# Cross-attention pairs: where the value sums and the small jobs stand between the halves

## The edit

In a pair, jobs move from behind the second score to a place between the first score and the second half's maximum products. Both value sums move from behind the first score to the end of the pair; in a pair that has maximum products and no job the first of the two stays between the halves. `TURNS`, VectorE and ScalarE follow the same order. ScalarE's copy of a finished group's sums moves behind the second exponential. One value job of each pass moves by a period, into the pair that has a QS job (27, 59 and 91).

```diff
-V_PERIODS = (19, 21, 23, 25, 26, 35, 39, 44)
+V_PERIODS = (19, 21, 23, 25, 27, 35, 39, 44)

+def turns_of(k):
+    units = [("M", n) for n in units_of(k)]
+    return units[0:2] + aux_of(k) + units[2:4]
-TURNS = [u for k in range(-LEAD, KEND + 3) for u in [("M", n) for n in units_of(k)] + aux_of(k)]
+TURNS = [u for k in range(-LEAD, KEND + 3) for u in turns_of(k)]

 # ScalarE
                 for k in range(K0, KEND + 3):
-                    for s in (2 * k, 2 * k + 1):
-                        ...
-                    if k >= PPG and k % PPG == 0:
-                        ...
+                    exponential(2 * k)
                     for kind, i in aux_of(k):
                         ...
+                    exponential(2 * k + 1)
+                    if k >= PPG and k % PPG == 0:
+                        ...
+                        act.activation(OTs[:, :], ACC[:, 0:L], ACT.Copy).then_inc(s_sums_read, 1)

 # VectorE: reduced(n) holds what stood in the loop over units_of(k)
+                    for n in units[0:2]:
+                        reduced(n)
                     for kind, i in aux_of(k):
                         ...
+                    for n in units[2:4]:
+                        reduced(n)

 # TensorE
                 for k in range(-LEAD, KEND + 3):
-                    units = units_of(k)
-                    for n in units[0:2]:
-                        maximum_unit(n)
-                    if 0 <= k < KEND:
-                        score_start(2 * k)
-                        ...
-                    if 1 <= k <= KEND:
-                        sums(2 * k - 2)
-                        sums(2 * k - 1)
-                    for n in units[2:4]:
-                        maximum_unit(n)
-                    if 0 <= k < KEND:
-                        score_start(2 * k + 1)
-                        ...
-                    for kind, i in aux_of(k):
-                        small_job(kind, i)
+                    units, jobs = units_of(k), aux_of(k)
+                    def half_pair(half):
+                        s = 2 * k + half
+                        for n in units[2 * half:2 * half + 2]:
+                            maximum_unit(n)
+                        if 0 <= k < KEND:
+                            score_start(s)
+                            ...
+                    half_pair(0)
+                    between = 1 <= k <= KEND and units and not jobs
+                    if between:
+                        sums(2 * k - 2)
+                    for kind, i in jobs:
+                        small_job(kind, i)
+                    half_pair(1)
+                    if 1 <= k <= KEND:
+                        if not between:
+                            sums(2 * k - 2)
+                        sums(2 * k - 1)
```

More of the change, by code:

```diff
@@ L611, in _, with exponential @@
             def _(act):
-                for k in range(K0, KEND + 3):
-                    for s in (2 * k, 2 * k + 1):
[L614 to L618, removed]
-                    if k >= PPG and k % PPG == 0:
[L620 to L624, removed]
+                def exponential(s):
+                    if 0 <= s < SPG * NG:
+                        act.wait_ge(s_scores, s + 1)
+                        if s >= 4:
+                            act.wait_ge(s_sums, s - 3)
+                        act.activation(PTs[s % 4], ST[s % 2], ACT.Exp, scale=SCALE).then_inc(s_probs, 1)
+                for k in range(K0, KEND + 3):
+                    exponential(2 * k)
                     for kind, i in aux_of(k):
@@ L650, in _ @@
                             ins.then_inc(s_spare_read, 1)
+                    exponential(2 * k + 1)
+                    if k >= PPG and k % PPG == 0:
+                        g = k // PPG - 1
+                        act.wait_ge(s_sums, SPG * (g + 1))
+                        if g >= 1:
+                            act.wait_ge(s_out_turned, g)
+                        act.activation(OTs[:, :], ACC[:, 0:L], ACT.Copy).then_inc(s_sums_read, 1)
             @block.vector
             def _(dve):
-                for k in range(K0, KEND + 3):
[L655 to L674, removed]
@@ new lines, in reduced @@
+                def reduced(n):
+                    g, u = divmod(n, UPG)
+                    if n >= UPG:
+                        dve.wait_ge(s_max_scores, n + 1)
+                        dve.tensor_reduce(mx[:, g % 2, u % 8, u // 8:u // 8 + 1], max_bank(n), AX.X,
+                                          ALU.max).then_inc(s_max_reduced, 1)
+                    elif n % 2:
+                        dve.wait_ge(s_max_scores, n + 1)
+                        at = (4, 0, 2)[n // 2 % 3]
+                        dve.tensor_reduce(mx[:, 0, u % 8 - 1:u % 8 + 1, u // 8], ps[:, at:at + 2, :], AX.X,
+                                          ALU.max).then_inc(s_max_reduced, 2)
+                    if u == UPG - 1:
+                        dve.wait_ge(s_max_reduced, n + 1)
+                        link_dve(dve.tensor_reduce(nm[:, :], mx[:, g % 2, :, :], AX.X, ALU.max, negate=True))
+                        q = Qg[:, g % 2].rearrange("p a (t m) -> p a t m", t=2)
+                        nm_ = nm.rearrange("p (a t) -> p a t", t=2)
+                        link_dve(dve.tensor_copy(q[:, :, :, SR].bitcast(F32R), nm_))
+                        dve.tensor_tensor(q[:, :, :, SR + 1], nm_, q[:, :, :, SR], ALU.subtract).then_inc(s_max_parts, 1)
@@ L675, in _ @@
+                for k in range(K0, KEND + 3):
+                    units = units_of(k)
+                    for n in units[0:2]:
+                        reduced(n)
                     for kind, i in aux_of(k):
@@ L796, in _ @@
                 for k in range(-LEAD, KEND + 3):
-                    units = units_of(k)
-                    for n in units[0:2]:
-                        maximum_unit(n)
-                    if 0 <= k < KEND:
-                        score_start(2 * k)
-                        for j in (0, 2, 1, 3):
-                            mm = score(2 * k, j)
-                        mm.then_inc(s_scores, 1)
+                    units, jobs = units_of(k), aux_of(k)
[5 more added lines that the diff above has]
+                            score_start(s)
+                            for j in (0, 2, 1, 3):
+                                mm = score(s, j)
+                            mm.then_inc(s_scores, 1)
+                    half_pair(0)
[5 more added lines that the diff above has]
+                    half_pair(1)
                     if 1 <= k <= KEND:
-                        sums(2 * k - 2)
+                        if not between:
+                            sums(2 * k - 2)
                         sums(2 * k - 1)
-                    for n in units[2:4]:
-                        maximum_unit(n)
-                    if 0 <= k < KEND:
-                        score_start(2 * k + 1)
-                        for j in (0, 2, 1, 3):
-                            mm = score(2 * k + 1, j)
-                        mm.then_inc(s_scores, 1)
-                    for kind, i in aux_of(k):
-                        small_job(kind, i)
         qls = small[:, 0:64].rearrange("p (r h) -> p r h", h=H)
```

## The computation

```python
x = x + xattn(layernorm(x), ctx, ctx)   # 16 heads of 16, 256 queries, 4096 keys, batch 2
x = x + attn(layernorm(x))              # local and global linear attention
x = x + ffn(layernorm(x))               # grouped attention, then 8 experts, top 2
# xattn, the part that matters here:
scores = einsum('bhqd,bhkd->bhqk', q @ Wq + bq, k @ Wk + bk) * 0.25
out    = einsum('bhqk,bhkd->bhqd', softmax(scores), v @ Wv + bv)
```

## Baseline

| what | before |
|---|---|
| time, median of three runs | 857.61 us (855.4 to 858.0) |
| profiled execution, its own time | 855.11 us |
| span of the profiled execution | 853.4 us |
| TensorE (PE) matmul busy | 724.5 us, 85% |
| VectorE (DVE) busy | 544.6 us, 64% |
| ScalarE (ACT) busy | 481.2 us, 56% |
| maximum products, L718 | 512, 514 ns each |
| their reductions, L659 | 448, 684 ns each, 81.3 us idle before them |
| exponentials, L618 | 256, 1024 ns each, 103.6 us idle before them |

### One profiled run, no edit

One profiled execution on the slowest core, in us unless ns is written; L12 is line 12 of the kernel. 1 busy time (PEld: TensorE's weight loads), 2 busy tenths in 40 slices (PEclk: granted clock), 3 DMA queues, 4 the chain that ended last, 5 costly groups with the idle time before them and its releaser, 6 DMA issues. The chain is left out here.

```text
span 853.4 us, 15466 instructions
## 1 busy us (share of the span) xinstructions
PE 724.5 (85%) x6192; PEld 455.1 (53%) x6192; DVE 544.6 (64%) x1063; ACT 481.2 (56%) x662; POOL 94.3 (11%) x161
## 2 busy tenths in 40 slices
PE   5798999999999999999998988289997658758984
PEld 3365455565555655556555455255664535447773
DVE  5469687877777777777874018776664668551224
ACT  2222477777776777767677866366555346524221
POOL 0100222003220032200004201200000110110000
PEclk9858699999999999999999999689999769968998
DMA  8759113554235542355420000140000060000000
GB/s 275 102 84 145 26 21 56 75 76 63 38 50 76 75 56 38 57 76 75 58 75 1 2 1 1 35 176 1 2 2 1 1 193 6 14 1 1 1 1 25
DMA packets 23072, 43.93 MB, mean 51 GB/s; under 512 B 8345, under 2 KB 16666, under 8 KB 19926
## 3 DMA queue, kind: packets, MB, share of 16 engines
q1 hardware_dynamic: 22312, 42.56, 28.1%
q10 hardware_dynamic: 690, 0.40, 0.2%
HBM read 17.00 MB, written 0.52 MB: 21 GB/s over the span
## 5 line engine op out<-in xcount | busy, mean ns | idle before, releaser
L659 DVE TENSOR_REDUCE mx<-ps 128x1 f32<-128x512 f32 x448 | 283.7, 684 | 81.3 <-PE ps L718 81.3
L618 ACT ACTIVATE PT<-ps 128x1024 f32<-128x1024 f32 x256 | 260.6, 1024 | 103.6 <-PE ps L736 98.4
L718 PE MATMUL ps<-stack,QSx 48*128 48x512 f32 x512 | 169.1, 514 | 22.2 <-DVE mx L659 16.0
L752 PE MATMUL ps<-PT,Vg 128*32 128x256 f32 x2048 | 140.5, 386 | 5.4 <-ACT PT L618 4.7
L718 PEld LDWEIGHTS ps<-stack,QSx 48*128 48x128 f32 x512 | 69.0, 194 | 125.7 <-DVE mx L659 60.0
L736 PE MATMUL ps<-QTx,stack 50*128 50x256 f32 x1024 | 132.1, 293 | 0.1
L736 PEld LDWEIGHTS ps<-QTx,stack 50*128 50x128 f32 x1024 | 108.3, 188 | 16.4 <-issue 7.7
L752 PEld LDWEIGHTS ps<-PT,Vg 128*32 128x32 f32 x2048 | 52.2, 109 | 49.7 <-ACT PT L618 14.2
L1256 PE MATMUL ps<-identb,big 128*128 128x128 bf16 x464 | 37.5, 233 | 22.9 <-PEq L975 12.5
L1485 DVE TENSOR_REDUCE Qg<-ps 128x2 f32<-128x512 f32 x64 | 41.3, 684 | 15.8 <-PE ps L1288 15.2
L1419 ACT ACTIVATE Vg<-ps 128x1024 bf16<-128x1024 bf16 (+2 forms) x40 | 35.5, 892 | 23.4 <-PE ps L1256 20.8
(11 more groups left out here) (279 smaller groups left out, 906.5 us busy)
## 6 DMA issues: line engine op xcount, KB each, us to landing
stack<-kpt SPq DMA_DIRECT2D x192, 128.0 KB, 4.7
ctxn<-in_ctx_dram SPq DMA_DIRECT2D x8, 512.0 KB, 9.9
ctxT<-in_L_ffn_w_dram SPq DMA_DIRECT2D x8, 512.0 KB, 6.8
big<-in_L_ffn_w_dram SPq DMA_DIRECT2D x8, 512.0 KB, 7.2
kpt<-in_L_attn_Wqkv_w_dram SPq DMA_DIRECT2D x1, 768.0 KB, 5.2
X<-in_x_dram SPq DMA_DIRECT2D x1, 512.0 KB, 4.9
out_dram<-X SPq DMA_DIRECT2D x2, 256.0 KB, 2.2
biases<-in_L_attn_Wqkv_b_dram SPq DMA_DIRECT2D x1, 384.0 KB, 5.4
```

The lines of the kernel that those rows point to most:

```text
L618: act.activation(PTs[s % 4], ST[s % 2], ACT.Exp, scale=SCALE).then_inc(s_probs, 1)
L659: dve.tensor_reduce(mx[:, g % 2, u % 8, u // 8:u // 8 + 1], max_bank(n), AX.X, ALU.max).then_inc(s_max_reduced, 1)
L718: pe.matmul(max_bank(n), QSx[t, g % 2, r // 2, :], stack[t, g % 2, r // 4, 512 * c:512 * c + 512], start=True, stop=True).then_inc(s_max_s ...
L752: mm = pe.matmul(ACC[32 * j:32 * j + 32, 0:L], Vg[:, g % 2, v0:v0 + 32], PTs[s % 4][:, L * j:L * j + L], start=(t == 0), stop=(t == SPG - 1))
```

## Timing with the edit

New time over old: 0.971, so faster.

The changed kernel takes 830.86 us (median of four runs, 828.87 to 835.21) against 856.5 us before (four runs, 854.56 to 858.0): a ratio of 0.971, with a 95% interval of 0.966 to 0.976. The profiled executions differ by 23.2 us (spans of 853.4 and 830.2 us).

What follows compares the result with a forecast made beforehand. The prediction took VectorE and TensorE waiting for each other once a pair in the attention loop as the bound. Savings of 12 us (pairs without a job) and about 3 us (last pairs) went with a forecast of 844 us, from 837 to 851.

Steps and rivals of the forecast that it cites:

- The diagnosis: Attention loop, pairs without a job: both sums in one half make VectorE wait 0.45 us for TensorE in a 2.94 us pair.
- the price of parting the sums: Pairs with maximum products and no job: 1.14 us against 1.07 together, plus one more turn between score and sum; 2.70 us taken.
- floors of 2.48 us (VectorE) and 2.38 us (TensorE): Pairs with maximum products and no job: least time on each engine, TensorE's before the price of parting the sums.
- Its two terms, 12 and 3 us: Savings forecast: 49 pairs without a job times 0.24 us is 12 us; about 16 last pairs give 3 us.
- The last pairs: Pairs without maximum products: most of TensorE's 0.20 us wait for ScalarE before a value sum goes; about 16 pairs, 3 us.
- Pairs with a job: Attention loop, 60 pairs: the change only swaps the halves there, so they stay near 3.54 us.
- the fear that jobs ahead of the second score would hold up the exponentials: Rival: 0.1 us in 60 pairs, with parting costing 0.25 us or more per added turn, gives 863 us; chance of slower 0.04.
- Moving three value jobs into a neighbour's pair: Three pairs lose a job to a neighbour and the joined pair is longer by as much: nil.
- The path: End of the attention loop: all savings count in the kernel's time, as the next stage starts when the loop ends.

## Looking back

### Why the direction was right and the size too small

**The cause.** The kernel got faster because, in pairs without a job, the value sums of one step now stand in each half. Parting alone, put into the kernel before, took it from 854.76 to 837.72 us; taking only the parting out of the changed kernel put it from 830.86 to 850.57 us. The pair fell from 2.94 to 2.51 us, and 45 such pairs make 18.1 of the 23.2 us between the two profiled executions.

**The diagnosis was right.** The prediction said that with both sums in one half VectorE and TensorE wait for each other once a pair, as three banks don't bridge the long half. With both sums in one half the pair takes 2.94 us with full reductions, 2.67 us with the reductions cut to half of the columns, and 2.43 us with 32 of the 512 columns (one run for each cut). One reduction takes 0.68, 0.42 and 0.19 us on average in these three kernels, and the pair less one reduction is 2.24 to 2.26 us in all three. So one reduction a pair stands on the path: the first one behind the sums, whose bank the fourth maximum product behind them waits for. With half of the columns VectorE waited for 3.7 of 8 us, so it is the hand-over of the bank that costs, not VectorE's busy time. No run gave the products a fourth bank.

**The step that failed is the price of parting the sums, and with it the size of the pair after the change.** The prediction set floors of 2.48 us (VectorE) and 2.38 us (TensorE) and then wrote "I take 2.70 us": a price of 0.32 us for parting. Measured was 2.51 us. With reductions of half the columns TensorE takes 2.33 us for a pair with the sums joined, where it waits for no bank, and at most 2.47 us with them parted. So the floor of 2.38 was near, but parting costs TensorE about 0.14 us, less than half of the 0.32. That is what the distances between starts give: the joined sums of the kernel before start at 436.44, and the work behind them 1.00 us later:

```profile
437.44 0.50 PE L718 MATMUL ps<-stack,QSx 48*128 48x512 f32 x2
```

A sum of one step takes 0.57 us to the next start, so two take 1.14 against 1.00 together. The prediction set the 1.14 beside 1.07, which is the length of the joined block and not a distance. The further turn between score and sum that it added on top was not there: with the sums parted and half reductions the starts run 0.57 us from sum to maximum product, 0.33 to score and 0.33 to sum, 1.23 us a half.

VectorE does not set the 2.51 us either. In the kernel before, two reductions in a row take 1.29 us and four 2.48, so each further one adds 0.60 and four a pair are 2.40 us; in the changed kernel they start 0.63 us apart. With half reductions the pair lost only 0.04 us, to 2.47. So the gain of a pair was 0.43 us and not 0.24. There are 48 such pairs after the change, and not the 49 that the prediction counted. Its two terms, 12 and 3 us, taken from 857.6 give 842.6 us; the 844 that it stated leaves 1.4 us without a term.

The Trainium skill states under TensorEngine Tiling (Array Packing), section "Key Properties", that a change of tiling mode drains TensorE. The sums use tiles of 128 rows and 32 columns, the products around them 48 rows on 128 columns, and parting adds two such changes to a pair. The trace does not contradict the rule, and it bounds the price here: whatever the two changes cost lies within the net 0.14 us of the parting.

**The last pairs were sized at 3 us and gave 4.6.** The prediction removed a 0.20 us wait in 16 pairs. From pair 108 to the last copy the time fell from 46.92 to 42.32 us over 20 pairs. The 11 pairs from 116 to 126 fell by 2.1 us, 0.19 each, which is the wait that the prediction saw; the seven from 109 to 115 fell by 2.1 us as well, 0.31 each. With the old order of the last pairs put back into the changed kernel the stretch took 46.97 us again.

**Pairs with a job were expected to stay near 3.54 us, and did**, with two exceptions. Two pairs with a key job (29 and 61) grew from 3.54 to 4.17 us, which cost 1.3 us. And the fear that jobs ahead of the second score would hold up the exponentials by 0.1 us in each of 60 pairs did not come true: the median of the job pairs is 3.54 us in both traces.

**Moving three value jobs into a neighbour's pair was called nil and gave 1.0 us.** A pair freed of its value job fell by 1.02 us, to the new 2.52 us, while the pair that took the job grew by only 0.70 us. With the sums of all pairs of the changed kernel joined again the freed pair took 2.95 us, so the gain comes from the parting.

**The path was right: the next stage starts when the loop ends.** The last copy of the loop comes 21.6 us earlier (501.71 to 480.08) and the end 23.2 us earlier. The remaining 1.6 us lie behind the loop, in code that was not changed. That stretch took 351.2 to 352.9 us in the traces of the experiments, 351.7 before and 350.1 after, and no run told why it varies.

### What to carry to other kernels

When two engines pass work through a few buffers, look at how far apart the producer's pieces stand, not only at the sums of busy time. A long block of other work in the producer's order makes both wait. Cutting it in two and spreading the halves recovered nearly all of the wait here: the pair came down to 2.51 us, 0.04 above TensorE's own time. To see whether the hand-over of buffers is the limit, shorten the consumer's instruction: where the period shrinks by as much as one instruction does, although the consumer has time to spare, it is. Price the cut by distances between starts in the trace, around a short block and around a long one (here 0.57 us twice against 1.00), and don't set a distance beside a length.

### What the runs showed of the hardware

A small VectorE cast waits for GpSimd. At the end of pair 28, VectorE turns the row maxima into the rows that go into the scores. Timeline of the kernel before:

```profile
300.44 0.17 DVE L673 CAST Qg<-nm 128x8 fp32r<-128x8 f32 x1
...
300.92 0.61 POOL L567 CAST kpt<-kr 128x512 fp32r<-128x512 f32 x1 [44.79 <-ACT kr L633]
```

and of the changed kernel, where the key job comes half a pair earlier and GpSimd is at work at that moment:

```profile
291.50 1.28 POOL L574 TENSOR_TENSOR kpt<-kr,kpt 128x512 f32<-128x512 f32 x1
...
292.06 0.75 DVE L681 CAST Qg<-nm 128x8 fp32r<-128x8 f32 x1
```

The same cast of 8 columns takes 0.75 us instead of 0.17 and ends at 292.81, as GpSimd's instruction does (291.50 and 1.28 make 292.78). Pair 29, by the starts of its exponentials, takes 4.16 us instead of 3.54. With the jobs at the end of the pair and the sums parted, no key-job pair took over 3.55 us. The Trainium skill says under SBUF — State Buffer, section "Who interferes with whom", that a cast can use a port pair that VectorE shares with GpSimd, and that whoever comes second waits for the whole instruction. The trace agrees in the two end times. The run of the changed kernel with half reductions shows it at full length: there the cast began 0.03 us behind such a GpSimd instruction, took 1.28 us and ended at 280.37, the GpSimd instruction at 280.34. In all traces a cast that met no GpSimd instruction took 0.17 to 0.18 us. No run was made to isolate it.

The start of the loop ran at the lower clock for longer in the profiled execution of the changed kernel. Busy time by stretch (the granted clock stands behind GpSimd's busy time): before, and then after.

```profile
100.00:104.00 4.00, 4.00 (x31) 2.06 (x30) 2.10 (x4) 2.28 (x3) 1.89 (x2) 0.77 0.00 0
```

```profile
100.00:104.00 4.00, 4.00 (x16) 1.76 (x17) 1.75 (x4) 2.01 (x4) 1.18 (x2) 0.50 0.01 2
```

TensorE was busy all of both stretches, at 0.50 of 2.4 GHz (1.2 GHz) throughout in the second and for part of the first. Pair 2 began between 100.3 and 106.3 us in the eight traces, whatever the edit, so nothing of this is put down to the change.
